# A two-layer attention and mixture-of-experts block: parameters in the first transfer, one transpose for the maxima, gated weight loads, new orders

**Profiler page.** One profiled execution on the slowest core, in us unless ns is written; L12 is line 12 of the kernel. 1 busy time (PEld: TensorE's weight loads), 2 busy tenths in 40 slices (PEclk: granted clock), 3 DMA queues, 4 the chain that ended last, 5 costly groups with the idle time before them and its releaser, 6 DMA issues.

```text
span 108.3 us, 2871 instructions; the slowest of 8 cores (106.7 to 108.3 us)
## 1 busy us (share of the span) xinstructions
PE 101.2 (93%) x1078; PEld 91.0 (84%) x1078; DVE 59.9 (55%) x212; ACT 61.6 (57%) x181; POOL 11.9 (11%) x22
## 2 busy tenths in 40 slices
PE   6989998399899999999999998899999999999991
PEld 4778883386699999999998897899987989999990
DVE  5498938477864842342761576778435527612231
ACT  2562436018467666578468941674798673777650
POOL 8920000002002000020000002800000026000000
DMA  2879999999992000000000000000000000000000
GB/s 49 178 219 303 330 304 350 322 330 333 333 312 104 9 0 0 0 0 6 0 0 6 0 0 0 6 3 0 6 0 0 0 6 3 24 0 0 0 6 24
DMA packets 3489, 9.66 MB, mean 89 GB/s; under 512 B 394, under 2 KB 1298, under 8 KB 3476
## 3 DMA queue, kind: packets, MB, share of 16 engines
q1 hardware_dynamic: 3328, 9.27, 27.2%
q10 hardware_dynamic: 148, 0.20, 0.5%
HBM read 9.34 MB, written 0.13 MB: 87 GB/s over the span
## 4 chain that ended last, share of the span: by engine, by line
PE 84%; DVE 4%; DMA 4%; issue 3%; ACT 1%; SPq 1%
PE bank L440 27%; PE bank L433 26%; PE bank L387 4%; PE bank L396 4%; DMA early_sb<-early 4%; PE bank L361 4%; PE bank L372 3%; PE bank L320 3%; PE bank L402 2%; PE bank L341 2%; PE bank L380 2%; ACT probs L502 1%; PE bank L355 1%; PE bank L410 1%; PE bank L425 1%
## 5 line engine op out<-in xcount | busy, mean ns | idle before, releaser
L526 ACT ACTIVATE hidden<-bank,late_sb 128x128 f32<-128x128 f32 x128 | 39.2, 366 | 23.0 <-PE bank L433 22.6
L433 PE MATMUL bank<-xt,w_sb 128*128 128x128 f32 x256 | 38.2, 278 | 0.4 <-DVE k_tile L594 0.4
L440 PE MATMUL bank<-w_sb,hidden 128*128 128x128 f32 x256 | 37.2, 277 | 0.0
L433 PEld LDWEIGHTS bank<-xt,w_sb 128*128 128x128 f32 x256 | 33.1, 192 | 1.2 <-DVE k_tile L594 0.7
L440 PEld LDWEIGHTS bank<-w_sb,hidden 128*128 128x128 f32 x256 | 32.6, 192 | 0.5 <-issue 0.4
L761 DVE SCALAR_TENSOR_TENSOR early_sb<-bank,gates,early_sb 128x128 f32<-128x128 f32 x32 | 11.2, 349 | 15.3 <-PE bank L440 14.8
L647 DVE TENSOR_REDUCE max_cols<-bank 128x4 f32<-128x512 f32 x16 | 10.1, 683 | 5.1 <-PE bank L372 5.1
L286 POOL TENSOR_TENSOR rstd<-var_eps,minus_half 128x1 f32<-128x1 f32 x8 | 4.4, 549 | 76.7 <-DVE var_eps L614 76.7
L502 ACT ACTIVATE probs<-bank 128x512 f32<-128x512 f32 x16 | 8.4, 602 | 4.8 <-PE bank L387 4.8
L320 PE MATMUL bank<-warm 128*128 128x256 bf16 x42 | 8.2, 332 | 3.0 <-issue 1.9
L320 PEld LDWEIGHTS bank<-warm 128*128 128x128 bf16 x42 | 4.8, 119 | 2.8 <-DVE warm L773 1.1
(11 more groups left out here) (88 smaller groups left out, 96.3 us busy)
## 6 DMA issues: line engine op xcount, KB each, us to landing
w_sb<-experts SPq DMA_DIRECT2D x16, 512.0 KB, 14.7
attn_w_sb<-attn_w SPq DMA_DIRECT2D x1, 384.0 KB, 5.8
ctx_sb<-ctx_w ACTq DMA_DIRECT2D x1, 192.0 KB, 3.0
ident_sb<-ident_q SPq DMA_DIRECT2D x1, 128.0 KB, 3.0
out<-early_sb SPq DMA_DIRECT2D x2, 64.0 KB, 1.6
late_sb<-late SPq DMA_DIRECT2D x1, 76.0 KB, 6.4
early_sb<-early SPq DMA_DIRECT2D x1, 74.5 KB, 4.1
early_sb<-early SPq DMA_DIRECT2D x1, 64.0 KB, 2.7
```

The lines of the kernel that those rows point to most:

```text
L433: last = pe.matmul(bank_of(piece)[:, columns(n)], w_sb[:, layer, e, columns(2 * half + n)], xt2[:, b, :], start=True, stop=True)
L440: last = pe.matmul(y_of(layer, b, e), hidden_of(layer, b, e)[:, c, :], w_sb[:, layer, e, FF + c * P:FF + (c + 1) * P], start=c == 0, stop= ...
L526: ins = act.activation(hidden_of(layer, b, e)[:, c, :], bank_of(piece)[:, columns(n)], (ACT.Relu, ACT.Gelu)[layer], bias=late_sb[:, C_B1 + ...
```

**Timings so far.**

| | before |
|---|---|
| measured time, median of 3 runs | 109.36 us (109.30 to 109.44) |
| the profiled execution's own time | 110.08 us |
| its span on the slowest core | 108.3 us (cores 106.7 to 108.3) |
| PE busy in the span | 101.2 us, 93% |
| PE busy in the two expert products, L433 and L440 | 38.2 + 37.2 us |
| PE busy in fills, L320 | 8.2 us, 42 matmuls |
| DVE, ACT, POOL busy | 59.9, 61.6, 11.9 us |
| mean granted clock of the slowest core | 1.0 |

**Task.**

```
x = x + attention0(layernorm(x), ctx, ctx, tau, delta)   # 16 heads of 8, scores * tau + delta, softmax
x = x + moe0(layernorm(x))   # 8 experts, 128 -> 512 -> 128, relu, top 2 by logits, softmax of the two
x = x + attention1(layernorm(x), ctx, ctx, tau, delta)
x = x + moe1(layernorm(x))   # same sizes, exact gelu, softmax over 8, top 2, renormalised
```

**Change tried.**

1. The first transfer carries x of batch 0 together with the parameters (tau, the biases); x of batch 1 comes in the third transfer by itself.
2. The shifts (`delta`) are sent by a transfer straight into the four rows of `shift_tile` where they belong; before, a matmul placed them and ScalarE copied the result. The row of ones and the biases in rows come in a transfer of their own.
3. The maxima of the four units of a head group go to four neighbouring columns of one 128x128 tile, so that one transpose turns all (before: four transposes of tiles, with one column in 32 used). The keys' ones stand in four different rows, and one VectorE operation with a broadcast adds the turned maxima to all four query units.
4. VectorE's half of the queries is one operation over two units in place of two.
5. Layer 0's experts 3 to 7 are loaded only after piece `PV:0,0,1` has been read; layer 1's experts only after `Y:0,0,0` has been read.
6. TensorE, ScalarE and VectorE have new orders. The fills go from 42 matmuls to 31, and `A:0,1` stands ahead of `B:0,0`.

```diff
-fill:17,7,0 shift:0 key0:0,0 xT1:0,0 key0:0,1 q:0,0,0 q:0,0,1 key0:1,0 key0:1,1 xT1:0,1 fill:1,1,1 A:0,0 q:0,1,1 value:0 rows:0
-fill:6,3,2 q:0,1,0 mT:0,0,0 mT:0,0,1 fill:7,3,3 B:0,0,0 B:0,0,1 A:0,1 PV:0,0,0 PV:0,0,1 PV:0,0,2 pT:0,0,0 pT:0,0,1 PV:0,0,3
-fill:2,5,4 pT:0,0,2 pT:0,0,3 value:1 fill:2,2,5 mT:0,1,0 mT:0,1,1 oT:0,0 key1:0 fill:2,7,6 wo:0,0 B:0,1,0 B:0,1,1 key1:1 key1:2
...
-gb:0,1 wo:1,0 Y:0,1,5,0 Y:0,1,5,1 Y:0,1,6,0 Y:0,1,6,1 Y:0,1,7,0 Y:0,1,7,1 xT2:1,0 lg:1,0 H:1,0,0,0 H:1,0,0,1 xT1:1,1 H:1,0,1,0
...
-pT:1,1,0 pT:1,1,1 pT:1,1,2 gT:1,0 fill:3,2,8 pT:1,1,3 fill:1,3,9 H:1,0,5,0 Y:1,0,4,0 oT:1,1 H:1,0,5,1 Y:1,0,4,1 wo:1,1 H:1,0,6,0
...
+fill:17,7,0 key0:0,0 fill:1,1,1 xT1:0,0 key0:0,1 q:0,0,0 q:0,0,1 key0:1,0 key0:1,1 A:0,0 xT1:0,1 rows:0 fill:1,3,2 q:0,1,1
+q:0,1,0 fill:2,6,3 value:0 fill:6,6,4 mT:0,0 A:0,1 B:0,0,0 B:0,0,1 PV:0,0,0 PV:0,0,1 fill:2,3,5 PV:0,0,2 mT:0,1 PV:0,0,3
+pT:0,0,0 pT:0,0,1 pT:0,0,2 pT:0,0,3 B:0,1,0 B:0,1,1 oT:0,0 value:1 fill:2,4,6 wo:0,0 key1:0 key1:1 PV:0,1,0 PV:0,1,3 PV:0,1,1
...
+Y:0,1,6,0 Y:0,1,6,1 Y:0,1,7,0 xT2:1,0 Y:0,1,7,1 H:1,0,0,0 H:1,0,0,1 lg:1,0 H:1,0,1,0 Y:1,0,0,0 xT1:1,1 H:1,0,1,1 q:1,1,0 q:1,1,1
...
-            sp.dma_start(early_sb[:, 0:P], early[:, 0:P]).then_inc(in_first, 16)
+            sp.dma_start(early_sb[:, 0:N_FIRST], early[:, 0:N_FIRST]).then_inc(in_first, 16)
             sp.dma_start(ident_sb[:, :], ident_q).then_inc(in_ident, 16)
-            sp.dma_start(early_sb[:, P:N_EARLY], early[:, P:N_EARLY]).then_inc(in_early, 16)
+            sp.dma_start(X[:, 1, :], early[:, N_FIRST:N_EARLY]).then_inc(in_x1, 16)
...
+                    if (layer, e) == (0, AT_ONCE):
+                        sp.wait_ge(*read_out(("PV", 0, 0, 1)))
+                    elif (layer, e) == (1, 0):
+                        sp.wait_ge(*read_out(("Y", 0, 0, 0, 0)))
                     sp.dma_start(w_sb[:, layer, e, :], experts[layer * EXPERTS + e]).then_inc(in_expert[layer][e], 16)
...
-                    for n in range(2):
-                        last = pe.transpose(bank_of(piece)[:, columns(n)], max_cols[:, b, 2 * half + n, :], ident)
-                    last.then_inc(attn_full, 1)
+                    pe.transpose(bank_of(piece)[:, 0:P], max_cols[:, b, :], ident).then_inc(attn_full, 1)
...
-            act.wait_ge(shift_zeros, 1)
-            act.dma_start(shifts_sb[0:2, :], shifts).then_inc(in_shifts, 16)
+            act.wait_ge(row_zeros, 1)
+            act.dma_start(shift_tile[ROW_SHIFT::HROWS, :], shift).then_inc(in_shift, 16)
+            act.wait_ge(row_zeros, 2)
+            act.dma_start(ones_sb[0:1, :], ones).then_inc(in_ones, 16)
...
-                for n in range(2):
-                    j = 2 + n
-                    ins = dve.tensor_scalar(q_tile[:, b, j, :], bank_of(piece)[:, columns(n)], tau_sc[:, b:b + 1],
-                                            q_bias[:, b, layer, j:j + 1], ALU.mult, ALU.add)
-                ins.then_inc(reading(piece), 1)
+                dve.scalar_tensor_tensor(out=q_tile[:, b, 2:4, :], in0=bank_of(piece)[:, 0:2 * P].rearrange("p (j t) -> p j t", t=P),
+                                         scalar=tau_sc[:, b:b + 1], in1=q_bias[:, b, layer, 2:4].unsqueeze(2).broadcast_to([P, 2, P]),
+                                         op0=ALU.mult, op1=ALU.add).then_inc(reading(piece), 1)
...
-                dve.tensor_reduce(max_cols[:, b, :, at], bank[n][:, :].rearrange("p (j s) -> p j s", s=P), AX.X, ALU.max, negate=True)\
+                dve.tensor_reduce(max_cols[:, b, at:at + UNITS], bank[n][:, :].rearrange("p (j s) -> p j s", s=P), AX.X, ALU.max, negate=True)\
                    .then_inc(reading(("A", layer, b), n), 1)
...
-                dve.tensor_tensor(q_max[:, b, at, :], bank_of(piece)[:, 0:2 * P].rearrange("p (j t) -> p j t", t=P), q_tile[:, b, at, :],
+                dve.tensor_tensor(q_max[:, b, :, :], bank_of(piece)[:, 0:P].unsqueeze(1).broadcast_to([P, UNITS, P]), q_tile[:, b, :, :],
                                   ALU.add).then_inc(reading(piece), 1)
...
```

More of the change, by code:

```diff
@@ L34 @@
 HIDDEN = 4
-E_X, E_TAU = 0, T
+AT_ONCE = 3
+E_X, E_TAU = 0, P
 E_BQ = E_TAU + NB
@@ L41 @@
 E_ONE = E_BV + LAYERS
-N_EARLY = E_ONE + 1
+N_FIRST = E_ONE + 1
+N_EARLY = N_FIRST + P
 W_K0 = T
@@ L54 @@
 N_ROWS = R_BG + EXPERTS
-S_PLACE = T
-S_ROWS = T + P
-N_SHIFTS = S_ROWS + N_ROWS
+N_ONES = P + N_ROWS
 C_B1, C_WG = 0, LAYERS * EXPERTS * FC
@@ L78 @@
[L78 to L81, removed]
@@ new lines @@
+H:0,0,1,1 Y:0,0,0,1 H:0,0,2,0 Y:0,0,1,0 H:0,0,2,1 Y:0,0,1,1 H:0,0,3,0 wo:0,1 H:0,0,3,1 Y:0,0,2,0 H:0,0,4,0 Y:0,0,2,1 H:0,0,4,1
+Y:0,0,3,0 H:0,0,5,0 Y:0,0,3,1 xT2:0,1 H:0,0,5,1 H:0,0,6,0 gT:0,0 lg:0,1 Y:0,0,4,0 H:0,0,6,1 Y:0,0,4,1 H:0,1,0,0 Y:0,0,5,0
+H:0,0,7,0 gb:0,0 Y:0,0,5,1 H:0,0,7,1 Y:0,0,6,0 Y:0,0,6,1 Y:0,0,7,0 Y:0,0,7,1 H:0,1,0,1 H:0,1,1,0 Y:0,1,0,0 Y:0,1,0,1 H:0,1,1,1
+H:0,1,2,0 xT1:1,0 Y:0,1,1,0 H:0,1,2,1 q:1,0,0 q:1,0,1 Y:0,1,1,1 H:0,1,3,0 A:1,0 H:0,1,3,1 H:0,1,4,0 Y:0,1,2,0 Y:0,1,2,1
@@ new lines @@
+H:0,1,4,1 Y:0,1,3,0 mT:1,0 Y:0,1,3,1 H:0,1,5,0 B:1,0,0 B:1,0,1 Y:0,1,4,0 gT:0,1 H:0,1,5,1 H:0,1,6,0 PV:1,0,0 PV:1,0,2 PV:1,0,1
+PV:1,0,3 Y:0,1,4,1 pT:1,0,0 pT:1,0,1 pT:1,0,2 pT:1,0,3 H:0,1,6,1 H:0,1,7,0 oT:1,0 Y:0,1,5,0 gb:0,1 wo:1,0 Y:0,1,5,1 H:0,1,7,1
+Y:0,1,6,0 Y:0,1,6,1 Y:0,1,7,0 xT2:1,0 Y:0,1,7,1 H:1,0,0,0 H:1,0,0,1 lg:1,0 H:1,0,1,0 Y:1,0,0,0 xT1:1,1 H:1,0,1,1 q:1,1,0 q:1,1,1
+H:1,0,2,0 H:1,0,2,1 A:1,1 H:1,0,3,0 H:1,0,3,1 Y:1,0,0,1 Y:1,0,1,0 H:1,0,4,0 H:1,0,4,1 mT:1,1 Y:1,0,1,1 H:1,0,5,0 B:1,1,0 B:1,1,1
@@ new lines @@
+Y:1,0,2,0 H:1,0,5,1 Y:1,0,2,1 Y:1,0,3,0 PV:1,1,0 PV:1,1,2 PV:1,1,1 PV:1,1,3 Y:1,0,3,1 pT:1,1,0 pT:1,1,1 pT:1,1,2 pT:1,1,3
+Y:1,0,4,0 H:1,0,6,0 gT:1,0 oT:1,1 Y:1,0,4,1 H:1,0,6,1 wo:1,1 Y:1,0,5,0 gb:1,0 H:1,0,7,0 Y:1,0,5,1 H:1,0,7,1 Y:1,0,6,0 xT2:1,1
+Y:1,0,6,1 Y:1,0,7,0 H:1,1,0,0 lg:1,1 H:1,1,0,1 Y:1,0,7,1 H:1,1,1,0 Y:1,1,0,0 H:1,1,1,1 Y:1,1,0,1 H:1,1,2,0 Y:1,1,1,0 H:1,1,2,1
+Y:1,1,1,1 H:1,1,3,0 Y:1,1,2,0 H:1,1,3,1 Y:1,1,2,1 H:1,1,4,0 Y:1,1,3,0 H:1,1,4,1 Y:1,1,3,1 H:1,1,5,0 Y:1,1,4,0 H:1,1,5,1 gT:1,1
@@ L92 @@
+Y:1,1,4,1 H:1,1,6,0 H:1,1,6,1 gb:1,1 Y:1,1,5,0 Y:1,1,5,1 H:1,1,7,0 H:1,1,7,1 Y:1,1,6,0 Y:1,1,6,1 Y:1,1,7,0 Y:1,1,7,1
 """
@@ L100, in banks_of @@
     kind, at = piece[0], piece[1:]
-    if kind in ("shift", "rows"):
-        return (3,) if kind == "shift" else (1,)
+    if kind == "rows":
+        return (1,)
     if kind == "key0":
@@ L116, in banks_of @@
         return ()
-    if kind in ("q", "mT", "PV", "H"):
-        return (first + at[-1] + (kind == "q"),)
+    if kind in ("PV", "H"):
+        return (first + at[-1],)
+    if kind == "q":
+        return (first + 1 - at[2],)
     if kind == "pT":
@@ L122, in banks_of @@
         return () if at[3] else (first + 2 + at[2] % 2,)
-    return (first + {"xT1": 0, "oT": 1, "wo": 2, "xT2": 3, "lg": 2, "gT": 3, "gb": 2}[kind],)
+    return (first + {"xT1": 0, "mT": 0, "oT": 1, "wo": 2, "xT2": 3, "lg": 2, "gT": 3, "gb": 2}[kind],)
 def count_uses():
@@ L149, in turn_of, with build @@
     return (layer * NB + b) * EXPERTS + e
-def build(nc, early, ctx_w, ident_q, shifts, late, b2, attn_w, experts, out):
+def build(nc, early, ctx_w, ident_q, shift, ones, late, b2, attn_w, experts, out):
     stack = ExitStack()
@@ L159, in sem @@
             return stack.enter_context(nc.semaphore(name))
-        early_sb = sb("early_sb", [P, N_EARLY])
-        X = early_sb[:, E_X:E_X + T].rearrange("p (b d) -> p b d", b=NB)
+        early_sb = sb("early_sb", [P, NB * N_FIRST])
+        X = early_sb[:, :].rearrange("p (b d) -> p b d", b=NB)[:, :, 0:P]
         tau_raw, one_row = early_sb[:, E_TAU:E_TAU + NB], early_sb[:, E_ONE:E_ONE + 1]
@@ L168, in build @@
         ident = ident_sb[:, I_UNIT:I_UNIT + P]
-        shifts_sb, shift_tile = sb("shifts_sb", [P, N_SHIFTS]), sb("shift_tile", [P, T])
+        ones_sb, shift_tile = sb("ones_sb", [P, N_ONES]), sb("shift_tile", [P, T])
         attn_w_sb = sb("attn_w_sb", [P, len(ATTN_W) * P])
@@ L181, in build @@
         k_tile, q_tile, q_max = sb("k_tile", [P, LAYERS, NB, UNITS, P]), sb("q_tile", [P, NB, UNITS, P]), sb("q_max", [P, NB, UNITS, P])
-        max_cols = sb("max_cols", [P, NB, UNITS, P])
+        max_cols = sb("max_cols", [P, NB, P])
         v_sb = sb("v_sb", [P, LAYERS, NB, HEADS, VW])
@@ L196, in build @@
         bank = [stack.enter_context(nc.psum_tensor(f"bank{n}", [P, 512], F32)) for n in range(8)]
-        in_first, in_early, in_ctx, in_ident, in_shifts = sem("in_first"), sem("in_early"), sem("in_ctx"), sem("in_ident"), sem("in_shifts")
+        in_first, in_x1, in_ctx, in_ident = sem("in_first"), sem("in_x1"), sem("in_ctx"), sem("in_ident")
+        in_shift, in_ones = sem("in_shift"), sem("in_ones")
         in_late, in_attn_w, in_b2 = sem("in_late"), sem("in_attn_w"), sem("in_b2")
@@ L203, in build @@
         warm_ready, spread_zeros, spread_zeros_late = sem("warm_ready"), sem("spread_zeros"), sem("spread_zeros_late")
```

(100 more changed lines are left out.)

65 lines of the change are left out of this document (1 added, 64 removed).

**After the run.** The changed kernel takes 103.43 us (median of 4 runs, 103.33 to 103.47). The profiled execution took 103.47 us with spans of 101.0 to 101.4 us. The cores now end together; before they lay between 106.7 and 108.3 us.

A forecast was written before the change was run, and what follows sets the result against it. The prediction took PE to set the end, with layer 0's attention chain alternating between PE, VectorE and ScalarE before that. Its terms, 1.35 + 0.7 + 0.3 + 1.4 + 0.2 - 0.7 = 3.25 us, gave 106.1 us, range 104.4 to 108.3.

The forecast's parts named there:

- the turn between the layers: PE's three waits between layer 0 and layer 1, 0.9 us, get three more pieces ahead of them: 0.7 us gained.
- fills taken away: Four fills in layer 1's attention go, 0.3 us; the other removed fills only uncover waits they covered, 0.2 us.
- batch 1's scores standing ahead of batch 0's second product: Layer 0's attention: the new order delays batch 0's exponentials, minus 0.7 us, the earlier parameters and shifts included.
- four groups of transposes: Transposes of the maxima in attention: four groups become four single transposes, 1.35 us gained, half of it in layer 1.
- The instruction stall: PE stands 1.89 us at 18.7 us for its instructions; with fewer experts loaded at once, 1.4 us gained.
- The case in which the stall only moves: PE's wait for instructions only moves behind the later burst of weights; smaller gain, near 107.7 us, no chance given.
- the other terms: All but PE's wait for instructions: transposes 1.35, layer turn 0.7, fills 0.3 and 0.2, scores' order minus 0.7 us.

**Why the prediction was wrong.**

**The main cause of the gain is the new orders, and they were priced at next to nothing.** With the new operations, transfers and gates but the three engines' orders, fills and query banks of before, the kernel took 107.87 us; with the new ones too, 103.43. That is 4.4 of the 6.0 us. The prediction gave the orders 0.7 us at the turn between the layers and 0.5 for fills taken away, and took off 0.7 for batch 1's scores standing ahead of batch 0's second product, the earlier parameters and shifts included: 0.5 us in all. This is the step that failed, and with it the measured 103.43 us fell below the range of 104.4 to 108.3.

**The price of the scores' move left out what it frees.** The prediction saw only that batch 0's second product waits for batch 1's scores. That part is true: it starts at 14.6 instead of 14.0 us. But in the old order VectorE took batch 1's four maxima between batch 0's heads and its softmax end, 0.6 to 0.7 us each, and was the chain from 16.2 to 19.8 us. In the new order it takes them while ScalarE is at the exponentials. Batch 1's second product starts at 19.2 instead of 21.2 us, the first expert product at 24.7 instead of 26.1. With the new orders up to batch 1's first expert in layer 0, and the old ones behind it, the kernel took 105.77 us: these orders brought 2.1 us. Seven fills go there too, 0.8 us of work; put back in the changed kernel they moved that point by 0.5 us. No run moved the scores alone, so how much of the 2.1 us is theirs stays open.

**The standing in the expert stage was read from idle time alone.** The prediction took three waits of PE, 0.9 us, as standing at the turn between the layers and as nearly all there was to win. Only two of them are there (0.4 and 0.3 us, before 67.4 and 69.0 us); the third, 0.2 us before 89.0, is at the last router. Counted by start times, PE had 5.65 us of slack (waits and late starts) from batch 1's first expert in layer 0 to the end, and 0.43 of fills, with the orders of before put back behind that point; the new orders leave 3.37 and 0. That is 2.7 us of PE's time, of which the measured time shows 2.3 (105.77 to 103.43). Of the 2.7 us, 0.8 us are in the two attention stages of layer 1, whose heads and transposes now stand together, 0.6 at the last router, where the transpose and the logits now have other products between them, 0.4 of fills, and 0.4 at the turn between the layers, where the prediction had counted 0.7; the rest is spread over many pieces. The Trainium skill's page "Perfetto Trace Analysis", section "Summary: the profiler window per engine type", says that the end shown for a TensorE instruction is an estimate. The traces agree: an expert product's matmul is drawn 275 ns long where the next one starts 112 ns behind it, so a late start of under 0.16 us leaves no idle time at all.

**The transposes were priced rightly as work.** The prediction counted 1.35 us for four groups of transposes that become four single ones. With four transposes back in the changed kernel the last matmul ended 1.0 us later, about 0.8 of the 1.3 us of transposes put back (the measured time rose by 2.0, half of it beyond the span). In the orders of before less came through. All new operations and transfers together gave 1.1 us (109.01 to 107.87, with gates and old orders on both sides), but an undisturbed core's span fell only by 0.6 (106.4 to 105.8), for 1.75 us of work taken away. The other 0.5 us is a smaller spread: the slowest core's span lies 0.1 to 0.5 us above the fastest's where it was 0.4 to 1.2. That fits the transfer of the parameters, which in the kernel before landed at 5.8 us on one core and at 6.8 on another, and which the change moved into the first transfer; no run moved it alone. The prediction had no term of its own for it.

**The instruction stall had the right cause and the wrong size.** The prediction took 1.4 of the 1.89 us seen on the slowest core. Added to the kernel before alone, the two gates removed the stand on all cores, and gave 0.4 us (109.41 to 109.01). In the profiled execution the stand was 1.9 us on one core, 1.1 on another and up to 0.6 on the rest, and the slowest core changed from execution to execution. With the stand gone the slowest core still spanned 106.8 to 107.5 us, against 107.0 to 108.4. Without the gates the changed kernel took 103.51 us, within 0.1 of 103.43, and no core stood: its first instruction transfer came at 15.0 to 16.2 us rather than at 16.6 to 18.4. Why it comes earlier there was not tried. The case in which the stall only moves was put at 107.7 us; 109.36 less the other terms (1.85) is 107.5. The Trainium skill's page "Runtime: NRT & Kernel Launch", section "Instruction fetch mechanics", says that instructions are refilled in blocks of 16 KiB by the sequencer's own queue, one after the other; the records agree with 16,384 bytes in each of PE's transfers. The page calls this mostly hidden; here 1.9 us were not, on one core.

**What adds up.** Put in one after the other, the gates brought 0.4 us, operations and transfers 1.1, the orders up to batch 1's first expert in layer 0 2.1, the later orders 2.3: the sum is 5.9, and 6.0 before rounding. Taken out last, the gates count 0.1. Luck had a part in the distance, not in the miss: with the gates at their measured 0.4 in place of 1.4 the prediction's own sum would have been 2.25 us, further from 6.0.

**What to carry to other kernels.**

When a diff reorders hand-placed pieces, price the reordering by the chain through every engine: ask which work of the *other* batch sits between two links of this one, and whether an earlier input would let it run beside something else. On a bound engine count the slack by start times (rows of the chain that are long for their count), as idle time showed only 0.9 of 5.65 us here (from batch 1's first expert in layer 0 to the end). A stall seen on the slowest of eight cores in one execution is worth what the slowest core gains over many, not its length.

**What the runs showed of the hardware.**

The time beyond the span is not a constant. In the kernel before, in the same with the gates, and in the two kernels with the old orders throughout or behind batch 1's first expert, the measured time is 1.74 to 1.84 us over the slowest core's span in the same execution; in the changed kernel, gated or not, 2.0 to 2.1 us; with four transposes or with fills put back, 2.9 to 3.4. The records of PE's instruction transfers show a difference that goes with the last step. The kernel before has nine of them, the last starting at 100 to 103 us, inside the span. In the changed kernel without the gates all cores have eight. With the gates seven cores have eight, and one has a ninth that ends 2.35 us behind its last instruction. With four transposes four cores have such a ninth, with the fills back six, ending 3.2 to 3.5 us behind their last instruction. So a kernel whose instruction count lies near the edge of a block of 16,384 bytes may pay about 1 us at its end. That the transfer causes the time is inferred from these records; no run varied the count of instructions alone. The step from 1.8 to 2.0 us has another cause or none that the records show, as the ungated kernel makes it without a ninth transfer.

A fill in bfloat16 of 256 columns costs the same 0.11 us of PE's time as a float32 transpose of 128. With 31 fills the mean granted clock was 1.0 on all cores; it was 0.998 to 1.0 with 42.
